# One written-out order for all eight groups of a two-layer kernel, the values' bias behind the attention, and the bonus centred into the outputs' bank

### Which function is being tuned?

```python
def layer0(ctx, x, mask):                  # 32 sequences, 64 + 64 positions, 256 channels, 16 heads
    h = concatenate([ctx, x], axis=1)
    q = x @ q_w + q_b;  k, v = split(h @ kv_w + kv_b)
    p = softmax(where(mask, q @ k.T / 16, -inf))
    a = (p @ v) @ out_w + out_b + x
    n = a * rsqrt(mean(a**2) + 1e-6) * postnorm_w
    return gelu(n @ mlp_w1 + mlp_b1) @ mlp_w2 + mlp_b2 + x

def layer1(x, state):                      # 32 heads of 8
    xa = layer_norm(x); sx = shift(xa) - xa
    m = tanh((xa + sx * maa_x) @ maa_w1) @ maa_w2          # five mixes: w, k, v, r, g
    r, k, v, g = projections of xa + sx * (maa + m);  w = exp(-exp(time_decay + tanh(xw @ d1) @ d2))
    for l in range(64):                    # a scan along the sequence, one 8 x 8 state per head
        a = outer(k[l], v[l])
        y[l] = r[l] @ (faaaa * a + s);  s = a + w[l] * s
    y = group_norm(y) * gn_w + gn_b        # per head of 8
    x = x + (y * g) @ Wo.T
    return x + sigmoid(xr2 @ fWr.T) * (square(relu(xk2 @ fWk.T)) @ fWv.T)
```

### What does the change do?

1. `both` and the hardware loops are gone. Each of the five queues is a written-out list of steps for all groups, with an order of its own in every round; the turn of each bank is counted while TensorE's list is built.
2. ScalarE copies the values out of PSUM without a bias. Once, at the start, TensorE multiplies the bias by `out_w`, and VectorE adds the product to the output bias.
3. The product that centred the values is left out. The bonus takes the uncentred values, is multiplied by `centre`, and the centred outputs are accumulated into the same bank. ScalarE copies the sum and squares it from PSUM; VectorE's addition is left out.
4. Fillers at the start and the end have new numbers.

```diff
-    with pe.Fori(2, GROUPS - 2) as i:
-        both(i, i - 1, i - 2)
...
+def bias_row():
+    pe.wait_ge(l0_w, 16 * len(L0_LATER))
+    room(pe, "bias", 0)
+    for k in range(H):
+        last = mm(psum("bias")[:, 0:C], cols[:, VB, k:k + 1].broadcast_to([P, P]), out_w[:, k, :],
+                  start=k == 0, stop=k == H - 1)
...
-def v_centred(g):
-    filled(mm(psum("vc")[:, :], centre[:, :], v_sb[:, :], start=True, stop=True), "vc")
+def bonus_centred(g):
+    taken(pe, "bonus", g)
+    room(pe, "yc", g)
+    mm(psum("yc")[:, :], centre[:, :], bonus[:, :], start=True, stop=False)
 def y_centred(g):
     taken(pe, "y", g)
...
-              start=True, stop=True), "yc")
+              start=False, stop=True), "yc")
...
+# TensorE: the start, and the steady round around the scores of group 4
+hold(60, 5); hold(167, 5); v_proj(1, 0); v_proj(0, 0); k_proj(0, 0); q_proj(0); k_proj(1, 0)
+hold(19, 5); scores(0, 0); hold(44, 5); scores(1, 0); hold(61, 5); turn_max(0); hold(4, 5)
...
+mlp_down(1, 0, 3); mlp_down(1, 1, 3); gate_proj(2); scores(0, 4); y_sum(0, 2); bonus_centred(2)
+y_sum(1, 2); scores(1, 4); y_centred(2); turn_xa(3); ffn_value(1); turn_max(4); variance(2)
+scores_T(0, 4); maa(3); scores_T(1, 4); turn_rstd(2); mixes(3); attend(0, 4); attend(1, 4)
...
+# ScalarE
+def v_out(n, g):
+    freed(fn(v_one[:, 2 * n:2 * n + 2, :, 0:DH], psum(f"v{n}")[...], ACT.Copy), f"v{n}")
-def y_square(g):
-    taken(act, "yc", g)
-    fn(sq[:, :, :], yc[:, :, :], ACT.Square).then_inc(sq_done, 1)
+def y_keep(g):
+    full(act, "yc", g)
+    fn(yc[:, :, :], psum("yc")[:, :], ACT.Copy)
+    freed(fn(sq[:, :, :], psum("yc")[:, :], ACT.Square), "yc")
...
+# VectorE
-freed(tt(bonus[:, :], psum("bonus")[:, :], v_c[:, :], mult), "bonus")
+freed(tt(bonus[:, :], psum("bonus")[:, :], v_sb[:, :], mult), "bonus")
-def y_out(g):
-    freed(tt(yc[:, :, :].rearrange("p h t -> p (h t)"), psum("yc")[:, :], bonus[:, :], add), "yc")
```

More of the change, by code:

```diff
@@ L27 @@
 MASKED = -1e30
[L31 to L41, removed]
+BANK_OF = {
[8 rows of a table added]
+}
 MIX_ORDER = (2, 1, 3, 0, 4)
 SETUP = 15
+ONES_SET = 8
 L1_CONST = 2
@@ L77, in build @@
         wg_hi, wg_lo, fwr_hi, fwr_lo = (sb(n, [P, H, C], f32r) for n in ("wg_hi", "wg_lo", "fwr_hi", "fwr_lo"))
-        cols = sb("cols", [P, 19, H])
-        (QB, KB, POST, LN1W, LN1B, LN2W, LN2B, MAAX, MAA0, TD, U, GNW, GNB, FMK, FMR) = (
-            0, 1, 2, 3, 4, 5, 6, 7, 8, 13, 14, 15, 16, 17, 18)
+        cols = sb("cols", [P, 20, H])
+        (QB, KB, POST, LN1W, LN1B, LN2W, LN2B, MAAX, MAA0, TD, U, GNW, GNB, FMK, FMR, VB) = (
+            0, 1, 2, 3, 4, 5, 6, 7, 8, 13, 14, 15, 16, 17, 18, 19)
         b1 = sb("b1", [P, FC])
-        rows = sb("rows", [P, 3, C])
-        VB, OB, B2 = 0, 1, 2
+        rows = sb("rows", [P, 2, C])
+        OB, B2 = 0, 1
         ident = sb("ident", [P, P])
@@ L185, in build, with room @@
         bank_free = [sem(f"bank_free{b}") for b in range(8)]
+        used, place = [0] * 8, {}
         def psum(use):
-            return bank[BANK_OF[use][0]]
+            return bank[BANK_OF[use]]
         def first(g):
[L192 to L207, removed]
-        def full(eng, use, g):
[L211 to L217, removed]
+            return g == 0
+        def room(pe, use, g):
+            b = BANK_OF[use]
+            if used[b]:
+                pe.wait_ge(bank_free[b], used[b])
+            place[use, g] = used[b]
+            used[b] += 1
+        def full(eng, use, g):
+            eng.wait_ge(bank_full[BANK_OF[use]], place[use, g] + 1)
         def taken(eng, use, g):
-            eng.wait_ge(bank_free[BANK_OF[use][0]], uses_before(use, g) + 1)
+            eng.wait_ge(bank_free[BANK_OF[use]], place[use, g] + 1)
         def filled(ins, use):
-            ins.then_inc(bank_full[BANK_OF[use][0]], 1)
+            ins.then_inc(bank_full[BANK_OF[use]], 1)
         def freed(ins, use):
-            ins.then_inc(bank_free[BANK_OF[use][0]], 1)
+            ins.then_inc(bank_free[BANK_OF[use]], 1)
         w1_in, w1_hi_done, w1_split, nhi_done = (sem(n) for n in ("w1_in", "w1_hi_done", "w1_split", "nhi_done"))
@@ L282, in build @@
                     (centre, "centre"), (s0, "s0"), (edge, "edge")]
[L284 to L353, removed]
@@ L435, in scores @@
                 if bp == 0:
-                    for use in ("x", "o1", "at", "out"):
-                        room(pe, use, g)
+                    for b in range(R):
+                        if used[b]:
+                            pe.wait_ge(bank_free[b], used[b])
                     pe.wait_ge(mask_done, g + 1)
@@ L519, in mlp_up, with mlp_down @@
                 filled(last, f"m{n}")
-            def mlp_down(t, g, chunks=range(FC)):
-                if 0 in chunks:
+            def mlp_down(t, part, g):
+                chunks = range(part * FC // 2, (part + 1) * FC // 2)
+                if part == 0:
                     room(pe, f"mlp{t}", g)
@@ L529, in mlp_down, with hold @@
                               start=k == 0, stop=k == FC - 1)
-                if FC - 1 in chunks:
+                if part == 1:
                     filled(last, f"mlp{t}")
+            def hold(n, b):
+                for _ in range(n):
+                    mm(bank[b][:, 0:P], ones[:, :], ones[:, :], start=True, stop=True)
             def turn_xa(g):
@@ new lines, in _ @@
+            mlp_up(3, 0); mlp_down(0, 0, 0); mlp_down(1, 0, 0); mlp_down(0, 1, 0); mlp_down(1, 1, 0)
+            hold(15, 5); scores(0, 1); hold(28, 5); turn_xa(0); hold(5, 5); scores(1, 1); maa(0); mixes(0)
+            turn_max(1); scores_T(0, 1); proj("v", 0); proj("k", 0); scores_T(1, 1); decay1(0); proj("r", 0)
+            attend(1, 1); attend(0, 1); decay2(0); mix_gate(0); turn_att(1); q_proj(2); out_proj(1)
+            k_proj(0, 2); v_proj(0, 2); v_proj(1, 2); k_proj(1, 2); turn_norm(1); gate_proj(0); mlp_up(0, 1)
@@ new lines, in _ @@
+            mlp_up(1, 1); mlp_up(2, 1); mlp_up(3, 1); mlp_down(0, 0, 1); mlp_down(1, 0, 1); mlp_down(0, 1, 1)
+            mlp_down(1, 1, 1); bonus_sum(0); y_sum(0, 0); scores(0, 2); bonus_centred(0); turn_xa(1)
+            y_sum(1, 0); scores(1, 2); y_centred(0); maa(1); variance(0); turn_max(2); scores_T(0, 2)
+            turn_rstd(0); mixes(1); scores_T(1, 2); w_out(0); proj("v", 1); proj("k", 1); proj("r", 1)
+            attend(0, 2); attend(1, 2); turn_xc(0); decay1(1); turn_att(2); q_proj(3); decay2(1); out_proj(2)
@@ new lines, in _ @@
+            k_proj(0, 3); v_proj(1, 3); v_proj(0, 3); ffn_key(0); turn_norm(2); mix_gate(1); k_proj(1, 3)
+            ffn_recept(0); mlp_up(0, 2); mlp_up(1, 2); mlp_up(2, 2); mlp_up(3, 2); mlp_down(0, 0, 2)
+            mlp_down(1, 0, 2); mlp_down(0, 1, 2); mlp_down(1, 1, 2); bonus_sum(1); scores(0, 3); gate_proj(1)
+            y_sum(0, 1); scores(1, 3); turn_xa(2); y_sum(1, 1); bonus_centred(1); ffn_value(0); turn_max(3)
+            y_centred(1); scores_T(0, 3); variance(1); maa(2); scores_T(1, 3); turn_rstd(1); mixes(2)
@@ new lines, in _ @@
+            mlp_down(0, 0, 4); mlp_down(0, 1, 4); mlp_down(1, 0, 4); mlp_down(1, 1, 4); ffn_recept(2)
+            bonus_sum(3); scores(0, 5); gate_proj(3); ffn_value(2); scores(1, 5); y_sum(0, 3); turn_xa(4)
+            y_sum(1, 3); bonus_centred(3); turn_max(5); y_centred(3); scores_T(0, 5); variance(3); maa(4)
+            scores_T(1, 5); turn_rstd(3); mixes(4); attend(1, 5); w_out(3); attend(0, 5); proj("v", 4)
+            proj("k", 4); proj("r", 4); turn_att(5); turn_xc(3); decay1(4); v_proj(0, 6); q_proj(6); decay2(4)
@@ new lines, in _ @@
+            out_proj(5); v_proj(1, 6); k_proj(0, 6); k_proj(1, 6); turn_norm(5); mix_gate(4); ffn_key(3)
+            mlp_up(0, 5); mlp_up(1, 5); mlp_up(2, 5); mlp_up(3, 5); mlp_down(0, 0, 5); mlp_down(0, 1, 5)
+            mlp_down(1, 0, 5); mlp_down(1, 1, 5); bonus_sum(4); ffn_recept(3); scores(0, 6); y_sum(0, 4)
+            gate_proj(4); y_sum(1, 4); scores(1, 6); bonus_centred(4); turn_xa(5); y_centred(4); ffn_value(3)
+            turn_max(6); variance(4); scores_T(0, 6); maa(5); scores_T(1, 6); turn_rstd(4); mixes(5)
@@ new lines, in _ @@
+            attend(0, 6); attend(1, 6); w_out(4); proj("v", 5); proj("k", 5); proj("r", 5); turn_xc(4)
+            v_proj(0, 7); turn_att(6); decay1(5); mix_gate(5); decay2(5); q_proj(7); out_proj(6); ffn_key(4)
+            v_proj(1, 7); k_proj(0, 7); turn_norm(6); k_proj(1, 7); ffn_recept(4); mlp_up(0, 6); mlp_up(1, 6)
+            mlp_up(2, 6); mlp_up(3, 6); mlp_down(0, 0, 6); mlp_down(0, 1, 6); mlp_down(1, 0, 6)
+            mlp_down(1, 1, 6); gate_proj(5); bonus_sum(5); scores(0, 7); y_sum(0, 5); turn_xa(6)
@@ new lines, in _ @@
+            bonus_centred(5); y_sum(1, 5); scores(1, 7); y_centred(5); ffn_value(4); variance(5); turn_max(7)
+            maa(6); scores_T(0, 7); turn_rstd(5); mixes(6); scores_T(1, 7); w_out(5); proj("v", 6)
+            attend(0, 7); proj("k", 6); turn_xc(5); attend(1, 7); decay1(6); proj("r", 6); turn_att(7)
```

(144 more changed lines are left out.)

525 lines of the change are left out of this document (156 added, 369 removed), and 8 rows, old and new, of the table BANK_OF.

### What does the profiler show before the change?

The page is one execution under the profiler, slowest core; times in us unless marked ns, Lnnn a source line. Parts: engine busy times, 40 slices in busy tenths (PEclk is TensorE's granted clock), DMA queues, the critical chain, the costliest instruction groups (busy, mean ns, idle before and its releaser), DMA issues.

```text
span 611.1 us, 13758 instructions
## 1 busy us (share of the span) xinstructions
PE 537.3 (88%) x5528; PEld 445.9 (73%) x5528; DVE 410.3 (67%) x715; ACT 271.1 (44%) x530; POOL 304.7 (50%) x276
## 2 busy tenths in 40 slices
PE   5798789987999799979999799979998978988876
PEld 5687668766878587767887687868876756877675
DVE  3413455957597759784896759775878598548852
ACT  4237334534555464635554455446463634432012
POOL 4010137732794089705783379318850587138610
PEclk9989969998999799997999899979899997999899
DMA  8801006100600150021402060115001320023000
GB/s 289 304 11 53 1 4 145 53 1 1 140 1 27 52 118 20 0 77 38 99 0 77 0 137 0 39 40 127 13 1 35 73 67 1 19 52 87 1 18 18
DMA packets 21034, 34.22 MB, mean 56 GB/s; under 512 B 2816, under 2 KB 17408, under 8 KB 20864
## 3 DMA queue, kind: packets, MB, share of 16 engines
q1 hardware_dynamic: 20336, 33.21, 20.2%
q10 hardware_dynamic: 656, 0.43, 0.2%
HBM read 14.79 MB, written 2.10 MB: 28 GB/s over the span
## 4 chain that ended last, share of the span: by engine, by line
PE 45%; POOL 16%; DVE 15%; issue 10%; DMA 6%; ACT 4%; SPq 1%; POOLq 1%; ACTq 0%; DVEq 0%
PE quad L528 9%; POOL kv L1137 9%; PE bank L365 5%; DMA kv<-v_sb 4%; POOL kv L1116 4%; PE bank L384 4%; DVE raw_max L1222 4%; DVE kv L1342 3%; PE quad L473 3%; PE quad L517 3%; PE bank L559 2%; PE quad L485 2%; PE bank L609 2%; PE quad L420 2%; PE quad L429 1%
## 5 line engine op out<-in xcount | busy, mean ns | idle before, releaser
L1342 DVE TENSOR_TENSOR_SCAN kv<-w_sh,kv 128x512 f32<-128x512 f32 x64 | 119.6, 1889 | 3.3 <-POOL kv L1116 2.2
L1137 POOL TENSOR_TENSOR kv<-r,kv 128x512 f32<-128x512 f32 x64 | 102.8, 1619 | 23.5 <-DVE kv L1342 23.5
L1122 POOL TENSOR_TENSOR kv<-kv,xa 128x512 f32<-128x512 f32 x32 | 37.1, 1183 | 88.8 <-DVE kv L1307 88.8
L528 PE MATMUL quad<-w,prob_T 128*128 128x256 f32 x256 | 60.2, 384 | 0.0
L528 PEld LDWEIGHTS quad<-w,prob_T 128*128 128x128 f32 x256 | 47.4, 190 | 14.7 <-issue 9.2
L831 ACT ACTIVATE prob_T<-quad,mask_col 128x1024 f32<-128x1024 f32 x32 | 33.9, 1110 | 31.0 <-PE quad L473 31.0
L1116 POOL TENSOR_TENSOR kv<-k,kv 128x504 f32<-128x504 f32 x32 | 44.8, 1421 | 0.0
L1099 POOL TENSOR_TENSOR vare<-mv,eps 128x2 f32<-128x2 f32 x16 | 3.2, 200 | 83.4 <-DVE mv L1281 83.4
L1222 DVE TENSOR_REDUCE raw_max<-quad 128x8 f32<-128x1024 f32 x32 | 37.7, 1219 | 4.3 <-PE quad L450 4.3
L882 ACT ACTIVATE prob_T<-quad,b 128x256 f32<-128x256 f32 x64 | 26.9, 471 | 22.7 <-PE quad L517 22.7
L1307 DVE SCALAR_TENSOR_TENSOR kv<-bank,cols,sx 128x256 f32<-128x256 f32 x64 | 25.8, 477 | 16.4 <-PE bank L559 16.4
(11 more groups left out here) (205 smaller groups left out, 1341.9 us busy)
## 6 DMA issues: line engine op xcount, KB each, us to landing
kv<-v_sb SPq DMA_DIRECT2D x64, 255.5 KB, 4.9
h_T<-in_h_T SPq DMA_DIRECT2D x8, 512.0 KB, 4.9
x_tok<-in_x SPq DMA_DIRECT2D x8, 256.0 KB, 3.6
out<-o SPq DMA_DIRECT2D x8, 256.0 KB, 2.2
mask_i<-in_mask SPq DMA_DIRECT2D x8, 128.0 KB, 3.8
w<-in_w SPq DMA_DIRECT2D x1, 1024.0 KB, 10.4
kv<-in_sel SPq DMA_DIRECT2D x1, 512.0 KB, 8.3
rows<-in_rows ACTq DMA_DIRECT2D x1, 384.0 KB, 5.2
```

Of the source, the lines that this page charges most:

```text
L528: last = mm(psum(f"mlp{t}")[:, 0:C], hid[:, k, t * P:(t + 1) * P], w2[:, k, :], start=k == 0, stop=k == FC - 1)
L1122: tt(m, m, xa[:, :, :, 1:L + 1].rearrange("p h b l -> p (h b) l"), add).then_inc(mixed_done, 1)
L1137: tt(states, r1[:, :, :, :].rearrange("p h b l -> p (h b) l"), states, mult).then_inc(rs_done, 1)
L1342: nc.vector.tensor_tensor_scan(states, w_sh[:, :, :, :].rearrange("p h b l -> p (h b l)"), states, 0.0, mult, add).then_inc(state_done, 1)
```

### What were the times without the change?

| | |
|---|---|
| time, median of 3 runs | 608.68 us (607.13 to 612.21) |
| profiled execution, its own time | 613.04 us |
| its span | 611.1 us |
| TensorE (PE) busy | 537.3 us, 88% |
| VectorE (DVE) busy | 410.3 us, 67% |
| GpSimd (POOL) busy | 304.7 us, 50% |
| ScalarE (ACT) busy | 271.1 us, 44% |
| mean granted TensorE clock | 0.946 |
| chain that ended last | PE 45%, POOL 16%, DVE 15%, issue 10%, DMA 6%, ACT 4% |

### What was expected?

TensorE was taken to set the time in the steady rounds. From 608.7 us, 38 came off for the rounds and 2 for the closing chains, and 5 were added at the start: 574 us, range 553 to 599.

### Faster or slower?

Change in run time: +0.43%.

The changed kernel takes 612.72 us (median of 20 runs, 611.01 to 616.46), the kernel before 610.23 us (median of 20, 607.13 to 616.79): a ratio of 1.0043, 95% interval 1.0022 to 1.0064. It is slower by 0.4%, where 574 us was forecast.

A forecast was written before the change was run, and what follows sets the result against it.

The forecast's parts named there:

- about 5.5 of the 7.4 us should come back: Steady rounds: work moved between scores, maxima and mixes recovers TensorE's idle and lost clock; -38 us over some seven rounds.
- it isn't the limit: VectorE loses 11.5 us of value additions and 5.5 us of output sums, but was held not to bound the kernel.
- The way to slower that the forecast named: Fillers wait for VectorE's results: 2 us more in each of seven rounds, 5 at the start, 627 us; slower 0.05.
- The forecast of 5 us lost to the 167 additional fillers: Start: fillers end at 18.4 us, all five projections follow, scores start near 26 instead of 21.14 us; +5.
- worth 2 us at the end: Closing chains: VectorE's sum of outputs and bonus, which stands in them, is dropped; about -2 us.

The follow-up runs named there:

- the written-out old order: The kernel before with its hardware loops written out on all five queues, nothing else changed: 610.31 us, ratio 1.0009.
- The old order with the new steps: The kernel before's order, written out with its fillers, plus ScalarE's value copies, bias through the output bias, bonus centred into the outputs' bank: 615.43 us, ratio 1.0067.

### Why was the prediction wrong?

**The main cause.** The forecast was that about 5.5 us of TensorE's idle time and low clock would come back in each of seven rounds, 38 us in all, because work was put into the gap between scores and mixes. The gap was filled, but five full rounds fell only from 330.6 to 325.1 us, 1.1 us each, and TensorE's idle time in them rose from 25.3 to 28.9 us. The work put ahead of the mixes, and the attention's products ahead of the projections, delay the second layer's keys, values and decays: in one steady round the mixes start 17.0 us in instead of 9.8, and the scans 42.2 instead of 32.4. Their block on VectorE and GpSimd then ends with the round instead of 12 us ahead of it, the MLP's sum and the next maxima stand in VectorE's list between and behind the scans, and TensorE waits there for the sum, 6.5 us in three of the five rounds, which it did not do before.

That the block sets the round is shown by what it is worth: the changed kernel without the products of keys and values on both engines took 592.95 us instead of 612.72, and its five rounds 313.4 us instead of 325.1. One engine's set alone gave most of that: 596.25 us without VectorE's, 597.77 without GpSimd's. In the kernel before, VectorE's set was worth 5 to 6 us instead of 16.5; GpSimd's was not taken out there. Leaving out products also takes away work, so 20 us is the most that the block can account for, about half of the 39 us by which the forecast missed. That the later start is what put the block on the chain is read from the traces: no run starts it earlier in the new order.

**The step that failed** is "about 5.5 of the 7.4 us should come back", the 7.4 being 4.8 us of idle time and 2.6 of low clock in a round. Busy time did fall, by 1.8 us a round with the better clock, but the idle time grew by 0.7. The step took TensorE's idle time as the price of its own list, and set VectorE aside because its busy share was low ("it isn't the limit"). A share of 67% over the span, the same before and after, says nothing of when in the round its block stands. In the kernel before 12 us of slack lay behind the scans; the new order used up that slack. The way to slower that the forecast named, moved work that itself waits for VectorE in the old gap, shows only in part: the mixes wait there for the end of the group norm, 0.9 us a round.

**What the forecast could have had at most.** Without the products the rounds took 62.7 us, 3.4 less than before. So even with the block away this order gives 3.4 us a round and not 5.5: TensorE still waits for the mixes behind the group norm (4.7 us in five rounds), for the turned normalisation (4.5) and for the output projection behind the gate (2.4). Shortening the group norm alone does not help: with one Newton step instead of three the kernel took 610.91 us. The 2.1 us a round that are missing even so are, by seven rounds, some 15 us, an estimate, and most of the other half of the miss.

**The start.** The forecast of 5 us lost to the 167 additional fillers was right, a little low: the scores started 6.1 us later (8.1 against the written-out old order), and with 100 of these fillers taken away the kernel took 606.33 us, 6.4 less. That kernel is faster than the one before, by 0.7%.

**The moved steps.** They were taken as neutral in the rounds and worth 2 us at the end. From the end of the last scan to the start of the last output it is 31.6 us before (576.2 to 607.8) and 32.1 after (574.6 to 606.7): nothing. The old order with the new steps took 615.43 us against 610.86 for the kernel before on the same chip, so in that order they cost 4 to 5 us. With the values' copies back on VectorE it took 617.9 us, so moving them back does not win this back; the two runs lose their time in different parts of the kernel, and what costs it stays open. Written-out queues are not the reason: the kernel before, written out, took 610.31 us.

**The sum.** By the two profiled executions: 6.1 us lost up to the first scores, 0.7 in the first group, 6.0 won in the next round, 5.5 in the five full rounds, 3.6 lost from the last scores to the end; together 1.2 us won. The medians say 2.5 us lost, since the profiled run of before was one of its slower ones (613.04 us). Against the kernel before written out, profiled at 610.07 us, the same parts are 8.1 lost, 1.6 lost, 5.7 won, 2.7 won and 0.7 lost, together 2.0 us lost, as the medians say. So the five rounds won 2.7 to 5.5 us where 5.5 in each was forecast; only the round ahead of them, when no group is in its last stage yet, won that much.

### What carries over to other kernels?

Filling an engine's gap pays only as far as what is put into it leaves the other engines' long blocks their slack: look for where in the round each block begins and ends, and what waits behind it in the same list, not for its busy share. Before a reorder is credited with idle time, follow the block that it delays to the end of the round. Do not read a cause from the shares of one chain: two profiles of the old order gave VectorE 15% and 31% of it. Size fillers at the start by the arrival of the data in the trace: here the weights' last half was ready at 12.2 us, and the first projection started at 18.4, behind the last filler.

### What did the runs show of the hardware?

VectorE's scans and GpSimd's large operations slow each other. In the round shown, two scans beside GpSimd's small copy and sums took 2.34 us together, 1.17 each; the last four scans, beside GpSimd's state reads, subtractions and sums, took 2.17 to 2.20 us each. GpSimd's state read took 1.27 us when VectorE was on other work and 1.71 beside a product and a scan. A gated product of 0.69 us (the mean before the change) took 2.64 beside a GpSimd subtraction of 2.35:

```profile
287.15 2.35 POOL L997 TENSOR_TENSOR h_lo<-h_T,h_hi 128x1024 fp32r<-128x1024 f32 x1
287.41 2.64 DVE L1276 TENSOR_TENSOR z<-z,gate 128x512 f32<-128x512 f32 x1
```

It ended 0.55 us after the subtraction did, as if it had waited and not shared. The Trainium skill, "SBUF — State Buffer", section "Who interferes with whom", says that a VectorE instruction with two inputs in SBUF contends with a GpSimd instruction that reads SBUF, and that the ports they share are locked for one of them at a time; the trace agrees, with 2.64 us for 0.69. It fits that leaving out the products of keys and values brought about the same on either engine, 15 us on GpSimd and 16.5 on VectorE: much of the block would then be done by one engine at a time, which no run here isolates. Without GpSimd's products the mean scan fell from 1.95 to 1.67 us, and without both to 1.61.
